# Layer norm of stream and context in another order, with the next attention's weights prepared in the same stage

## The edit

The two statistics and the two inverse roots (stream, context) become two groups: the stream with the first context block, and the other three context blocks. ScalarE normalises the context tiles with a scale and an offset, and makes both the full value and the high part of each chunk; DVE makes the low part, where `full` has four slots in place of two. The weights of the next attention are loaded behind the first context block, split by ScalarE (high) and GpSimd (low) in this stage and handed on, and the next stage leaves out the load and the split. The context's loads stand ahead of the row of gamma and beta for the stream.

```diff
-            sp.dma_start(w_raw[:], weights.rearrange("(k p) w -> p k w", p=P)).then_inc(weights_loaded, 16)
+            if ready is None:
+                sp.dma_start(w_raw[:], weights.rearrange("(k p) w -> p k w", p=P)).then_inc(weights_loaded, 16)
             sp.dma_start(mask_raw, mask_dram).then_inc(mask_loaded, 16)
             sp.wait_ge(mask_ready, 2)
...
-                    pe.wait_ge(w_split, 4)
+                    if ready is None:
+                        pe.wait_ge(w_split, 4)
                     pe.wait_ge(chunk_used, L.n_chunk["x", b] + 1)
...
-            act.wait_ge(weights_loaded, 16)
-            for k in range(KD):
-                for n in range(2):
-                    part = slice(n * (L.W // 2), (n + 1) * (L.W // 2))
-                    act.activation(w_hi[:, k, part], w_raw[:, k, part], ACT.Copy).then_inc(w_high, 1)
+            if ready is None:
+                act.wait_ge(weights_loaded, 16)
+                for k in range(KD):
+                    for n in range(2):
+                        part = slice(n * (L.W // 2), (n + 1) * (L.W // 2))
+                        act.activation(w_hi[:, k, part], w_raw[:, k, part], ACT.Copy).then_inc(w_high, 1)
             if gated:
                 act.wait_ge(small_loaded, NSM * 16)
                 act.activation(gate[:], gate[:], ACT.Tanh).then_inc(gate_ready, 1)
...
-def norm_stream_and_context(nc, sh, rows_dram, ctx_dram, cols_dram, out_hi, out_lo):
+def norm_stream_and_context(nc, sh, rows_dram, ctx_dram, cols_dram, out_hi, out_lo, weights, w_raw, w_hi, w_lo):
+
+
     CT = C // P
+    NT = XT + CT
+    FIRST = XT + ST
+    WH = w_raw.shape[2] // 2
...
+        w_part = lambda w, i: w[:, i // 2, i % 2 * WH:(i % 2 + 1) * WH]
+        group = lambda n: slice(0, FIRST) if n == 0 else slice(FIRST, NT)
 
         @block.sync
         def _(sp):
-            sp.dma_start(rows[:], rows_dram.partition_broadcast(P)).then_inc(rows_loaded, 16)
             for b in range(B):
                 sp.dma_start(ctok[:, b * ST:(b + 1) * ST, :],
                              ctx_dram[b * S:(b + 1) * S, :].rearrange("(t p) d -> p t d", p=P)).then_inc(ctx_loaded[b], 16)
+                if b == 0:
+                    sp.dma_start(w_raw[:], weights.rearrange("(k p) w -> p k w", p=P)).then_inc(weights_loaded, 16)
             sp.dma_start(cols[:], cols_dram).then_inc(cols_loaded, 16)
+            sp.dma_start(rows[:], rows_dram.partition_broadcast(P)).then_inc(rows_loaded, 16)
...
         @block.scalar
         def _(act):
-            act.wait_ge(x_var_ready, 1)
-            act.activation(x_root[:], x_var[:], ACT.Sqrt).then_inc(x_root_ready, 1)
-            for b in range(B):
-                at = slice(b * ST, (b + 1) * ST)
-                act.wait_ge(var_ready, b + 1)
-                act.activation(root[:, at], var[:, at], ACT.Sqrt).then_inc(root_ready, 1)
+            def square_root(n):
+                act.wait_ge(var_ready, 2 * n + 2 if n == 0 else 3)
+                act.activation(root[:, group(n)], var[:, group(n)], ACT.Sqrt).then_inc(root_ready, 1)
+
+            def normalise(b):
+                act.wait_ge(offset_ready, 1 if b == 0 else 2)
+                for t in range(b * ST, (b + 1) * ST):
+                    act.activation(ctok[:, t, :], ctok[:, t, :], ACT.Identity, scale=rstd[:, XT + t:XT + t + 1],
+                                   bias=offset[:, XT + t:XT + t + 1]).then_inc(normed, 1)
+
+            def chunk(n):
+                b, k = n // KD, n % KD
+                act.wait_ge(turned, n + 1)
+                if n >= 4:
+                    act.wait_ge(split, n - 3)
+                scale, bias = cols[:, 0, k:k + 1], cols[:, 1, k:k + 1]
+                act.activation(full[:, n % 4, :], sh.one(n), ACT.Identity, scale=scale, bias=bias).then_inc(full_ready, 1)
+                act.activation(out_hi[:, k, b * S:(b + 1) * S], sh.one(n), ACT.Identity, scale=scale, bias=bias).then_inc(high, 1)
+
+            square_root(0)
+            normalise(0)
+            act.wait_ge(weights_loaded, 16)
+            for i in range(4):
+                act.activation(w_part(w_hi, i), w_part(w_raw, i), ACT.Copy).then_inc(w_high, 1)
             act.wait_ge(cols_loaded, 16)
-            for n in range(B * KD):
-                act.wait_ge(turned, n + 1)
-                if n >= 2:
-                    act.wait_ge(split, n - 1)
-                k = n % KD
-                act.activation(full[:, n % 2, :], sh.one(n), ACT.Identity, scale=cols[:, 0, k:k + 1],
-                               bias=cols[:, 1, k:k + 1]).then_inc(scaled, 1)
+            chunk(0)
+            square_root(1)
+            chunk(1)
+            normalise(1)
+            normalise(2)
+            chunk(2)
+            chunk(3)
+            normalise(3)
+            for n in range(4, B * KD):
+                chunk(n)
 
         @block.gpsimd
         def _(pool):
+            for i in range(4):
+                pool.wait_ge(w_high, i + 1)
+                pool.tensor_tensor(w_part(w_lo, i), w_part(w_raw, i), w_part(w_hi, i).bitcast(FP32), ALU.subtract)
             pool.wait_ge(rows_loaded, 16)
             for t in range(1, XT, 2):
                 pool.wait_ge(x_normed, t + 1)
                 pool.tensor_tensor(sh.xs[:, t, :], sh.xs[:, t, :], rows[:, 0:D], ALU.mult).then_inc(x_scaled_pool, 1)
                 pool.wait_ge(x_scaled_pool, t // 2 + 1)
                 pool.tensor_tensor(sh.xs[:, t, :], sh.xs[:, t, :], rows[:, D:2 * D], ALU.add)
+
...
+        @block.vector
+        def _(dve):
+            def context_stats(b):
+                dve.wait_ge(ctx_loaded[b], 16)
+                for t in range(b * ST, (b + 1) * ST):
+                    dve.bn_stats(stats[:, XT + t, :], ctok[:, t, :]).then_inc(stats_done, 1)
+
+            def aggregate(n):
+                at = group(n)
+                for t in range(at.start, at.stop):
+                    dve.wait_ge(stats_done, t + 1)
+                    dve.bn_aggr(mv[:, t, :], stats[:, t, :]).then_inc(mv_ready, 1)
+                dve.wait_ge(mv_ready, at.stop)
+                if n == 0:
+                    dve.tensor_scalar(var[:, 0:XT], mv[:, 0:XT, 1], 1e-6, None, ALU.add).then_inc(var_ready, 1)
+                    at = slice(XT, at.stop)
+                dve.tensor_scalar(var[:, at], mv[:, at, 1], 1e-5, None, ALU.add).then_inc(var_ready, 1)
+
+            def inverse(n):
+                at = group(n)
+                dve.wait_ge(root_ready, n + 1)
+                inverse_root(dve, rstd_steps, n * NEWTON, rstd[:, at], var[:, at], root[:, at], newton[:, at])
+                dve.scalar_tensor_tensor(offset[:, at], mv[:, at, 0], -1.0, rstd[:, at], ALU.mult, ALU.mult).then_inc(offset_ready, 1)
+
+            for t in range(XT):
+                dve.bn_stats(stats[:, t, :], sh.xs[:, t, :]).then_inc(stats_done, 1)
+            context_stats(0)
+            aggregate(0)
+            context_stats(1)
+            inverse(0)
+            context_stats(2)
+            context_stats(3)
+            aggregate(1)
+            for t in range(0, XT // 2):
+                dve.tensor_scalar(sh.xs[:, t, :], sh.xs[:, t, :], mv[:, t, 0:1], rstd[:, t:t + 1],
+                                  ALU.subtract, ALU.mult).then_inc(x_normed, 1)
+            inverse(1)
+            for t in range(XT // 2, XT):
+                dve.tensor_scalar(sh.xs[:, t, :], sh.xs[:, t, :], mv[:, t, 0:1], rstd[:, t:t + 1],
+                                  ALU.subtract, ALU.mult).then_inc(x_normed, 1)
             for n in range(B * KD):
                 b, k = n // KD, n % KD
-                pool.wait_ge(high, n + 1)
-                pool.tensor_tensor(out_lo[:, k, b * S:(b + 1) * S], full[:, n % 2, :],
-                                   out_hi[:, k, b * S:(b + 1) * S].bitcast(FP32), ALU.subtract).then_inc(split, 1)
-
...
-            for n in range(B * KD):
-                b, k = n // KD, n % KD
-                dve.wait_ge(scaled, n + 1)
-                dve.tensor_copy(out_hi[:, k, b * S:(b + 1) * S], full[:, n % 2, :]).then_inc(high, 1)
-
+                dve.wait_ge(full_ready, n + 1)
+                dve.wait_ge(high, n + 1)
+                dve.tensor_tensor(out_lo[:, k, b * S:(b + 1) * S], full[:, n % 4, :],
+                                  out_hi[:, k, b * S:(b + 1) * S].bitcast(FP32), ALU.subtract).then_inc(split, 1)
             dve.wait_ge(rows_loaded, 16)
             dve.wait_ge(x_normed, XT)
             for t in range(0, XT, 2):
...
             normed = [of_layer2.enter_context(nc.sbuf_tensor(f"normed_{n}", [P, KD, C], FP32R)) for n in ("hi", "lo")]
-            norm_stream_and_context(nc, sh, ins["l1_norm"], ins["ctx"], ins["l2_norm"], *normed)
+            ready = [of_layer2.enter_context(nc.sbuf_tensor(f"l2w_{n}", [P, KD, M2.W], d)) for n, d in (("raw", FP32), ("hi", FP32R), ("lo", FP32R))]
+            norm_stream_and_context(nc, sh, ins["l1_norm"], ins["ctx"], ins["l2_norm"], *normed, ins["l2_w"], *ready)
```

(24 more changed lines are left out.)

## What the kernel has to compute

```python
# end of layer L1, on the stream (4, 256, 256)
x = out + hidden_state
mu = jnp.mean(x, axis=-1, keepdims=True)
var = jnp.var(x, axis=-1, keepdims=True)
x = (x - mu) * jax.lax.rsqrt(var + 1e-6) * gamma + beta

# layer L2, on the context (4, 512, 256), 16 heads of 16
a = _layer_norm(audio_kv, ln_gamma, ln_beta)          # rsqrt(var + 1e-5)
Q = (hidden_states @ Wq.T).reshape(B, Tt, HEADS, HEAD_DIM).transpose(0, 2, 1, 3)
K = (a @ Wk.T).reshape(B, Ta, HEADS, HEAD_DIM).transpose(0, 2, 1, 3)
V = (a @ Wv.T).reshape(B, Ta, HEADS, HEAD_DIM).transpose(0, 2, 1, 3)
scores = jnp.where(mask, jnp.einsum('bhtd,bhsd->bhts', Q, K) * scale, -jnp.inf)
out = jnp.einsum('bhts,bhsd->bhtd', jax.nn.softmax(scores, axis=-1), V)
return hidden_states + jnp.tanh(gate) * (out.transpose(0, 2, 1, 3).reshape(B, Tt, D) @ Wo.T)
```

## Where the time went without the edit

| what | value |
| --- | --- |
| time, median of 3 runs | 2100.67 us (2097.7 to 2105.66) |
| the profiled execution's own time, its span | 2111.07 us, 2109.3 us |
| PE busy over the span | 1889.2 us (90%) |
| DVE, ACT, POOL busy over the span | 1382.4, 1105.9, 674.9 us |
| 1556.40 to 1592.40 us: PE, DVE, ACT, POOL busy | 7.80, 29.55, 7.25, 16.06 us |
| 1592.40 to 1610.00 us: PE, DVE, ACT, POOL busy | 4.41, 8.39, 4.64, 13.84 us |
| 1610.00 to 1640.00 us: PE busy, granted clock | 23.66 us, 0.90 |

### Its profile

How to read it: one execution, slowest core, us unless ns; L and a number is a source line. 1 busy time by engine, 2 the same in 40 slices (tenths; PEclk the granted TensorE clock), 3 DMA queues, 4 the chain that set the end, 5 groups by cost and what they waited for, 6 DMA issues and landing times. The chain is left out here.

```text
span 2109.3 us, 44352 instructions
## 1 busy us (share of the span) xinstructions
PE 1889.2 (90%) x14464; PEld 1499.5 (71%) x14464; DVE 1382.4 (66%) x3359; ACT 1105.9 (52%) x2508; POOL 674.9 (32%) x1249
## 2 busy tenths in 40 slices
PE   4999999999979999999996989999944996799959
PEld 4888989888869988899885855555524553666638
DVE  5766667667766677666777547677554773577735
ACT  3655556555545555555553226666622465147642
POOL 2543445434424454444544000111124034201221
PEclk8999999999979999999998969999967898779979
DMA  5000000000010000000000230112014421632210
GB/s 202 29 16 21 15 20 13 12 20 16 6 63 16 22 5 20 20 15 20 5 21 29 61 88 17 37 53 53 6 45 145 152 84 39 229 107 82 74 43 21
DMA packets 55594, 102.52 MB, mean 49 GB/s; under 512 B 7633, under 2 KB 30813, under 8 KB 54689
## 3 DMA queue, kind: packets, MB, share of 16 engines
q1 hardware_dynamic: 54736, 100.21, 15.2%
q10 hardware_dynamic: 720, 0.53, 0.1%
HBM read 64.73 MB, written 23.40 MB: 42 GB/s over the span
## 5 line engine op out<-in xcount | busy, mean ns | idle before, releaser
L375 POOL TENSOR_TENSOR probs<-probs,denom 128x512 f32<-128x512 f32 x256 | 266.4, 1041 | 513.3 <-DVE denom L762 496.3
L1393 DVE CUSTOM_DVE_ANT_0 l1w_raw<-bank,spare 128x512 f32<-128x512 f32 x256 | 175.2, 690 | 78.7 <-PE bank L1186 62.4
L751 DVE CUSTOM_DVE_ANT_0 junk<-bank,zeros,lk_pair 128x512 f32<-128x512 f32 x256 | 190.0, 747 | 31.0 <-PE bank L44 25.9
L619 ACT ACTIVATE probs<-bank,neg_max 128x512 f32<-128x512 f32 x256 | 176.0, 688 | 64.6 <-DVE neg_max L751 64.6
L768 DVE TENSOR_TENSOR pt_lo<-bank,pt_hi 128x512 fp32r<-128x512 f32 x256 | 172.5, 674 | 5.7 <-ACT pt_hi L632 5.7
L632 ACT ACTIVATE pt_hi<-bank 128x512 fp32r<-128x512 f32 x256 | 152.2, 594 | 33.2 <-PE bank L486 33.2
L42 PE MATMUL bank<-pt_hi,v_hi 128*128 128x256 f32 x512 | 153.9, 301 | 7.6 <-DVE xs L738 5.7
L486 PE MATMUL bank<-ident,probs 128*128 128x128 f32 x1024 | 150.8, 272 | 0.6 <-POOL probs L375 0.6
L717 DVE SCALAR_TENSOR_TENSOR k_lo<-bank,cols,k_hi 128x512 fp32r<-128x512 f32 x128 | 96.0, 751 | 80.5 <-ACT k_hi L602 80.4
L42 PE MATMUL bank<-w_hi,ctx_hi 128*128 128x256 f32 x512 | 144.1, 281 | 1.8 <-DVE k_lo L717 1.8
L44 PE MATMUL bank<-w_hi,ctx_lo 128*128 128x256 f32 x512 | 144.2, 282 | 0.0
(11 more groups left out here) (412 smaller groups left out, 5757.2 us busy)
## 6 DMA issues: line engine op xcount, KB each, us to landing
raw<-in_packs_dram SPq DMA_DIRECT2D x17, 768.0 KB, 4.2
l3k_stack<-l_k_rows SPq DMA_DIRECT2D x32, 294.0 KB
l2k_stack<-l_k_rows SPq DMA_DIRECT2D x32, 196.0 KB
l1mask_terms<-l1mask_parts SPq DMA_DIRECT2D x48, 128.0 KB, 2.4
raw<-in_packs_dram SPq DMA_DIRECT2D x17, 277.0 KB
wq_all<-in_wq_dram SPq DMA_DIRECT2D x2, 2048.0 KB, 9.6
l_k_rows<-l2k_hi SPq DMA_DIRECT2D x16, 256.0 KB, 3.1
l_k_rows<-l3k_hi SPq DMA_DIRECT2D x16, 256.0 KB, 2.9
```

The source lines that it names most:

```text
L375: pool.tensor_tensor(probs[:, g % NPB, :], probs[:, g % NPB, :], denom[:, g % NPB:g % NPB + 1].broadcast_to([P, S]), ALU.mult)\
L619: act.activation(probs[:, g % NPB, :], s_bank(g), ACT.Exp, bias=neg_max[:, at], scale=SC0, accum_out=total[:, at]).then_inc(exp_ready, 1)
L751: dve.tensor_tensor_reduce(out=junk[:, g % 2, :], in0=s_bank(g), in1=zeros[:].broadcast_to([P, S]), scale=-SC0, scalar=lk_pair[:, b * QT + ...
L1393: dve.tensor_tensor_reduce(out=masked[:, n % 2:n % 2 + 1, :], in0=s_bank(n).rearrange("p (c k) -> p c k", c=1), in1=mask[:, G // 8, qt:qt ...
```

## Expected

The serial chain from the normalisation stage to the next attention's first query matmul, TensorE nearly idle, was taken to count in full: 2.5 us saved in the stage plus 5.5 to 6 behind, about 8.5, giving 2092 us, range 2085 to 2099.

## Timing with the edit

Faster: a run takes 0.62% less time than it did.

The changed kernel took 2093.58 us against 2106.15 us before (medians of 20 runs each), a ratio of 0.9938 with a 95% interval of 0.9917 to 0.9959. Two later comparisons gave 0.9962 (0.9925 to 1.0) and 0.9950 (0.9923 to 0.9978); their medians were 2095.12 against 2100.68 us and 2093.22 against 2103.19 us. These ratios are not quotients of the medians, and the two can differ by a tenth of a per cent. One run of the kernel before in the second comparison was slow (2131.38 us at a granted clock of 0.915) and is left out of the ratios. So the kernel is faster by about half a per cent.

What follows compares the result with a forecast made beforehand.

Steps and rivals of the forecast that it cites:

- Within half a per cent: Outcome for the whole kernel: time within half a per cent of the kernel before; chance 0.60.
- faster: Outcome for the whole kernel: a gain just above half a per cent (10.5 us), needing ScalarE without gaps; chance 0.35.
- The split by place: Saving divided between the normalisation stage, 2.5 us, and the head of the next attention, 5.5 to 6 us.
- the gate's small load: Next attention's head: issued at 1596.46, lands last near 1599.5, releases tanh; first query matmul 6.5 us after the stage's start.
- From there ScalarE sets the end: Normalisation stage: from the first context block, ready about 1564.5, ScalarE's work takes about 24 us, ending near 1588.5.
- The strongest way to the other side: Normalisation stage: GpSimd's subtractions delay DVE's small chain operations, weights delay context blocks; stage grows 12 us, time 2106.

## Looking back

### Why the prediction was right in its sum and wrong in one of its causes

**What made the kernel faster.** The main cause is the new order of the normalisation stage. With the new order alone, the weights left to the next attention as before, the stage (from its first DVE statistics to the end of DVE's last scaling) went from 41.52 to 34.23 us, and the first query matmul of the next attention came 7.3 us earlier after the stage's start. With the weights' preparation alone in the old order it came 2.3 us earlier; with both, as in the change, 8.3 to 8.6. The order's gain is an earlier start: ScalarE's first chunk began 20.7 us after the stage's first statistics before, 14.6 in the changed kernel and 12.4 with the order alone. Before, DVE normalised all stream tiles and took the statistics of all four context blocks ahead of the first normalised context tile, which started 18.1 us after the first statistics; with the order alone it takes the statistics of two blocks ahead of it, and that tile started at 9.1 us. From the first chunk to the stage's end nothing was gained (20.8 us before, 21.8 with the order alone), though DVE was relieved of normalising the context (5.5 us before) and making the high parts (6.4). How much each part of the order brings (groups, ScalarE's normalisation, four slots, order of the loads) was not tried. On top of the new order the weights bring only 1.0 to 1.3 us: the head of the next attention (from the stage's end to the first query matmul) becomes 5.8 us shorter, and the stage 4.8 us longer. In the times the change was worth 12.6, 5.6 and 10.0 us by the medians of three comparisons (ratios over the runs 0.9938, 0.9962 and 0.9950); 8.3 us of 2106 is 0.9961, just outside the first interval (0.9917 to 0.9959) and inside the other two.

**The time.** 8.5 us of saving, from 2100.67 to 2092 us, were forecast; the traces have 8.3, and the changed kernel took 2093.58 us. The kernel before took 2106.15 us in that comparison, so the times differ by 12.6 us, and that the absolute time came so close is in part luck of the spread. "Within half a per cent" was held likeliest (0.60) over "faster" (0.35); the first comparison lies at 0.62%, the later two at 0.38 and 0.50%.

**The split by place.** The prediction took 2.5 us for the stage and 5.5 to 6 for the head of the next attention. The traces have 2.5 and 5.8. In the head the reason was right: the gate's small load ends last, ScalarE waits 2.03 us for it, tanh starts at 1600.87, and the first query matmul comes 6.2 us after the next stage's start, where 6.5 was forecast. Two sizes cancelled here too: tanh starts 4.7 us after that start, where the gate's landing was put at 4.0, and from tanh to the matmul it takes 1.5 us instead of 2.5.

**The step that failed: "From there ScalarE sets the end".** This step took ScalarE's work, once the first context block is ready, for what sets the stage's length. The length came out as forecast through errors that cancelled. The 16 passes over turned 128x512 chunks, priced at 0.78 us each from single durations, start every 0.66 us (1570.92, 1571.59): about 10.6 instead of 12.5. The 16 normalisations, put at 0.42 each with no row behind the figure, were 4.04 us for eight: 8.1 instead of 6.7. The copies of the weights, which stood in the sum with 2.19, cost nothing on the path. The wait for DVE's second chain (the inverse root and the offset of the last three context blocks), put at 1 to 2 us, was 4.08. So the end of that chain and not ScalarE's work fixed the middle of the stage: in all six profiles with the new order the stage ended 17.7 us after the start of the second offset, which stood between 16.55 and 21.35 us after the first statistics. With GpSimd's weight subtraction moved behind its own stream tiles and nothing else changed, that wait fell to 0.80 and the stage to 35.99 us.

**The strongest way to the other side** was that GpSimd's subtractions hold up DVE's small chain operations, and the weights' transfer the context blocks, so that the stage grows by 12 us. It became 2.5 us shorter. The weights' part is real: against the new order alone they lengthen the stage by 4.8 us, 3.05 by the subtraction, shown by moving it, and 1.76 that fit the transfer. The subtraction held up the four stream tiles ahead of the chain; of the small operations it slowed one (0.56 us against 0.17), and the second chain took 2.28 us with and without the weights.

**How GpSimd held up DVE.** DVE's four stream tiles took 4.70 us beside a subtraction of 5.04 us in four pieces, 1.78 without one; in the old order four context tiles took 5.15 beside it and 1.38 without. DVE advanced at about the pace of GpSimd's pieces (1.26 us each). The Trainium skill, page "SBUF — State Buffer", section "Who interferes with whom", says that a DVE operation in a two-port mode and a GpSimd operation exclude each other for a whole instruction, and names `tensor_scalar` among those that can enter one; the traces agree, with 1.2 us on average for a tile that takes 0.41 alone (one `tensor_scalar` of the new order without the weights).

**A price that could have been taken better.** The prediction put ScalarE's normalisation of a tile at 0.42 us. The normalisation of a 128x256 tile lasted 585 ns, one every 0.49 us: (4.04 - 0.585) / 7. The Trainium skill, page "ScalarE: Activation LUTs", section "What ACT_TABLE_LOAD costs", prices an ACTIVATE with immediate scale and bias at 186 ns + 0.833 ns for each element of a row, plus about 93 ns for each per-partition pointer operand, and lets neighbours overlap by about 93 ns; with scale and bias as pointers an estimate from it is 585 ns and 0.49 us, and the trace agrees.

**Spread.** Outside the part from the stage's first statistics to the first query matmul, the profiled executions took 2041 to 2060 us, mostly in step with the granted clock of the run (0.938 to 0.928). The kernel with the new order alone, 7.3 us shorter in the trace, showed a ratio of only 0.9994 (0.9968 to 1.0020) over ten runs, and a lower clock fits that: their mean granted clock was 0.930, and that of the 27 runs of the kernel before beside them 0.933. Whether the clock was lower by chance or by the kernel is not shown. A straight line of time against clock through both (an estimate; 1.4 us for 0.001 of clock) puts the new order alone 6.4 us below the kernel before at the same clock, give or take 1.3. Lines drawn in the same way put the weights alone 1.0 us below (give or take 1.4), the changed kernel 5.4 and 5.0 us (1.5 and 1.3), and the changed kernel with GpSimd's weight subtraction later 6.4 and 7.5 us (1.3 and 1.7). They do not tell the new order alone from the whole change. They also count short, by about 2 us for the changed kernel (an estimate): the time saved was time at a low clock, 0.50 to 0.54 from the stage's first statistics to the first query matmul, and a kernel without it has a higher mean clock.

### What to carry to other kernels

When a preparation is moved into an earlier stage "in the shade", look in the earlier stage for the engine whose chain it slows, not for the engine that carries it: here GpSimd had the time, and DVE, with the chain that ScalarE waited for, paid. Put such work where DVE's tile operations do not stand on the path; moving one loop a few lines down brought the next stage's first query matmul 3.3 us nearer to the stage's start. Judge savings of a few microseconds by the length of the changed part in the trace, and by total times only over many runs, set beside their granted clocks.

### What the runs showed of the hardware

- GpSimd's `tensor_tensor` also holds up DVE's smallest two-input operations: in the second chain of the changed kernel the `tensor_tensor` of 128x12 took 0.51, 0.65 and 0.57 us beside GpSimd's scaling of the stream, and 0.17 in the first chain with GpSimd idle.
- The same program on one core granted TensorE the lower clock for tens of microseconds in some executions and not in others: in three of eight profiles it was at 0.50 for some 50 us, from about 50 us after the first query matmul on. In the 50 us ahead PE had been busy for 40.6 to 42.4 us where the clock then fell, and for 40.8 to 42.3 us in the five where it did not. 50 us of it at 0.50 held the work of roughly 34 us (300 matmuls against 436 in 50 us at 0.93).
